# Two transformer layers on one core: K's projection moves to another bank, the exponentials stand back to back, and TensorE's program is written out for both layers

## The chip, the core and the metric

The kernel runs on one core of one Trainium2 chip. A core has a matrix engine (TensorE, in the profile PE, with its weight loads as PEld), VectorE (DVE), ScalarE (ACT), GpSimd (POOL) and SyncE (SP), which here issues nearly all transfers. Each engine runs its own instructions in its own order, and they wait for each other on semaphores. The metric is the time of one execution on the device in microseconds. One profiled execution gives the trace.

## What is computed

Two layers, one after the other, over `x` of 4 x 256 tokens and width 128. Each has self attention, cross attention over a context of 4 x 256 rows of width 96, and a gated feed-forward, each behind a layer norm and with a residual. Cut to what matters:

```python
h = layernorm(x, g1, b1)
x = attention(h, h, wq1, wk1, wv1, wo1, bo1) + x       # 16 heads of 64
h = layernorm(x, g2, b2)
x = attention(h, ctx, wq2, wk2, wv2, wo2, bo2) + x
h = layernorm(x, g3, b3)
a, gate = split(h @ w_ff1 + b_ff1, 2)                   # 512 each
x = (a * gelu(gate)) @ w_ff2 + b_ff2 + x

def attention(x, cond, wq, wk, wv, wo, bo):
    q, k, v = x @ wq, cond @ wk, cond @ wv
    p = softmax(q k^T / 8)                              # per batch and head, 256 x 256
    return (p v) @ wo + bo
```

## The kernel before, in words

The 1024 tokens are eight tiles of 128, in two halves `c` of four tiles (two batches each). The heads are taken in eight pairs of 128 columns. The projections of Q, K and V are products of fp32r numbers, each operand split into a high and a low part, so that one product is three matmuls (`product`, lines 480 to 493); a low part is what VectorE gets when it subtracts the high part, which ScalarE has written, from the bank.

An attention is a row of *visits*: visit (n, c) is half `c` of head pair `n`, with batches b = 2c and 2c + 1. What TensorE does in one of them is written by hand in `visit` (667 to 674):

- `score_visit` (618): score rows for the maxima of a later batch (`score_rows`, 543, into `score`); keys x queries of batch 2c (`score_keys`, 561, 12 matmuls) into banks 0 and 1 of `score_t`; `shift` (582), which adds minus the maxima; the same for batch 2c + 1 into banks 2 and 3; score rows of one more batch.
- `project_visit` (650): K and Q of the next pair for this half, K into the bank `pv` and Q into `proj` (`qk_bank`, 123). It waits for the last copy out of `pv` (`heads_out_done`).
- `turn_maxima` (573): the row maxima turned into bank 1 of `score_t`, after a wait for the exponential of batch 2c, which reads banks 0 and 1.
- `weigh_visit` (657): the half before this one is finished. `sum_keys` (591) sums the exponentials over the keys into bank 0, and `weigh` (602) multiplies them with V into `pv`. In between TensorE waits for `qk_lo_out`, the low part of K, which VectorE reads out of `pv`.

On ScalarE a visit (890) is: exponential of batch 2c, high part of K, high part of Q, the turned maxima, exponential of batch 2c + 1, and the copy of the weighed heads out of `pv` (`heads_out`, 884). On VectorE (1085): two `maxima` reductions, low part of K (`qk_low`, 1062), the reciprocal of the key sums (`invert`, 1078), low part of Q. On GpSimd (434): the halves of the exponentials added (`add_keys`, 414), the heads scaled, and the weights of a later pair split.

An attention has an opening (`begin_self` or `begin_cross`, 689 and 712: values, first K and Q, first scores, then visits 0 and 1 of the first pair), a loop on the device over pairs 1 to 6 of two visits each (744), and closing visits of the last pair without projections (747 to 753), in which the weighing waits for `heads_out_done` instead. Then come the output projection (`project_out`, 676) and the transposes of the next norm (`turn_norm`, 495). After both attentions comes the feed-forward (`project_up` 766, `project_down` 803). TensorE has one more loop on the device around all this, over the two layers (836); the other engines' programs are written out per layer.

The first norm (`norm_first`, 1029) takes the moments of all eight tiles, waiting for the second half of x in between, then does the root's steps for all of them at once (`norm_rstd`, 991), and then scales tile by tile (`norm_scaled`, 1017, line 1021).

## Time and profile before

| | |
|---|---|
| median of 3 runs | 637.61 us (636.6 to 638.91) |
| the profiled execution | 637.31 us |
| its span, first to last instruction | 635.5 us |
| granted clock of TensorE, mean | 0.992 |
| busy: TensorE / weight loads | 599.8 / 458.8 us |
| busy: VectorE / GpSimd / ScalarE | 441.5 / 334.3 / 317.8 us |
| chain that ended last, by engine | TensorE 91%, ScalarE 3%, VectorE 3%, issue 2%, transfers 1% |

The chain is followed back from the last instruction, at each step to what released it or to the instruction before it on its engine. "Issue" in it is time in which an engine waited for nothing that the profile shows. The ends of matmuls are modelled, so that a distance between two starts says more than a single duration.

### The profile page before, as it was taken

How to read it: one execution, taken by the hardware profiler on the slowest of the kernel's cores; microseconds unless marked ns; L12 is line 12 of the kernel's file. 1: busy time of each engine (PE TensorE's matmuls, PEld its weight loads, DVE VectorE, ACT ScalarE, POOL GpSimd, SP SyncE). 2: the span in 40 equal slices, each digit the busy share in tenths (PEclk: the TensorE clock that was granted, in tenths of full speed). 3: DMA queues.
4: the chain of work that ended last, by engine and by line, in shares of the span. 5: the costliest groups of instructions: out<-in, count | busy, mean ns of one | idle time of the engine just before them, and what ended most of it. 6: DMA issues, size and time to landing. Idle time of an engine off the chain costs nothing.

```text
span 635.5 us, 18284 instructions
## 1 busy us (share of the span) xinstructions
PE 599.8 (94%) x6877; PEld 458.8 (72%) x6877; DVE 441.5 (69%) x654; ACT 317.8 (50%) x481; POOL 334.3 (53%) x405
## 2 busy tenths in 40 slices
PE   3989999999989999999989999999998999999997
PEld 2767777769767777768866677777796777777786
DVE  6567788754767788754857777877467777877473
ACT  2555565550645565552445555555245555555242
POOL 6235656684265656684121566666632766665420
PEclk9999999999989999999989999999999899999999
DMA  5003443351003432351001144334300143223201
GB/s 182 18 18 93 114 117 86 80 147 30 18 18 92 121 86 70 79 159 26 2 3 34 34 113 117 101 83 111 108 9 26 35 114 85 66 74 86 66 8 35
DMA packets 67162, 45.44 MB, mean 72 GB/s; under 512 B 7408, under 2 KB 63728, under 8 KB 67120
## 3 DMA queue, kind: packets, MB, share of 16 engines
q1 hardware_dynamic: 65856, 44.07, 25.1%
q8 instruction: 28, 0.46, 0.3%
q10 hardware_dynamic: 1184, 0.41, 0.2%
q0 software_dynamic: 80, 0.39, 0.2%
q14 instruction: 14, 0.11, 0.1%
HBM read 10.76 MB, written 0.52 MB: 18 GB/s over the span
## 4 chain that ended last, share of the span: by engine, by line
PE 91%; ACT 3%; DVE 3%; issue 2%; DMA 1%; SPq 0%; DVEq 0%; ACTq 0%
PE pv L611 19%; PE score_t L568 14%; PE score L682 9%; PE score L553 7%; PE pv L484 6%; PE score_t L597 6%; PE score_t L484 6%; PE score_t L587 5%; PE proj L484 5%; PE score_t L489 3%; PE pv L489 2%; PE proj L489 2%; PE score_t L578 1%; ACT probs_t L876 1%; PE score L484 1%
## 5 line engine op out<-in xcount | busy, mean ns | idle before, releaser
L421 POOL TENSOR_TENSOR key_sum<-probs_t 128x512 f32<-128x512 f32 x128 | 164.0, 1283 | 140.9 <-ACT probs_t L876 140.9
L1075 DVE TENSOR_REDUCE neg_wide<-score 128x4 fp32r<-128x1024 f32 x128 | 156.9, 1226 | 69.9 <-PE score L553 67.8
L876 ACT ACTIVATE probs_t<-score_t 128x1024 f32<-128x1024 f32 x128 | 130.1, 1022 | 45.6 <-PE score_t L587 45.6
L1083 DVE RECIPROCAL inv_rows<-score_t 128x256 f32<-128x256 f32 x64 | 112.5, 1757 | 40.1 <-PE score_t L597 39.7
L611 PE MATMUL pv<-probs_t,v_pair 128*32 128x256 f32 x2048 | 123.6, 382 | 4.6
L611 PEld LDWEIGHTS pv<-probs_t,v_pair 128*32 128x32 f32 x2048 | 62.3, 109 | 50.3 <-issue 18.3
L431 POOL TENSOR_TENSOR heads_t<-heads_t,inv_wide 128x512 f32 (+1 forms) x64 | 82.3, 1286 | 24.0 <-DMA inv_wide<-inv_rows 21.0
L887 ACT ACTIVATE heads_t<-pv 128x512 f32 (+1 forms) x64 | 38.2, 597 | 103.9 <-PE pv L611 103.9
L568 PE MATMUL score_t<-q_hi,k_lo 64*128 64x256 f32 x512 | 78.4, 290 | 8.4 <-ACT probs_t L876 6.9
L568 PE MATMUL score_t<-q_hi,k_hi 64*128 64x256 f32 x512 | 76.5, 281 | 0.0
L568 PE MATMUL score_t<-q_lo,k_hi 64*128 64x256 f32 x512 | 76.2, 280 | 0.0
L868 ACT ACTIVATE k_hi<-pv 128x512 fp32r<-128x512 f32 x64 | 38.3, 598 | 62.5 <-PE pv L489 62.1
L553 PEld LDWEIGHTS score<-k_hi,q_hi 64*128 64x128 f32 x512 | 45.1, 188 | 29.7 <-issue 24.2
L1066 DVE SCALAR_TENSOR_TENSOR k_lo<-pv,k_hi 128x512 fp32r<-128x512 f32 x64 | 44.3, 692 | 28.8 <-ACT k_hi L868 28.8
L682 PEld LDWEIGHTS score<-wo_sb,heads_t 128*128 128x128 f32 x512 | 58.4, 192 | 4.1 <-issue 4.1
L553 PE MATMUL score<-k_hi,q_hi 64*128 64x256 f32 x512 | 60.0, 309 | 1.3 <-DVE neg_wide L1075 0.7
L682 PE MATMUL score<-wo_sb,heads_t 128*128 128x128 f32 x512 | 61.0, 277 | 0.0
L568 PEld LDWEIGHTS score_t<-q_hi,k_lo 64*128 64x128 f32 x512 | 52.3, 187 | 10.9 <-ACT probs_t L876 7.5
L587 PE MATMUL score_t<-max_rows,pick 64*128 64x512 f32 x256 | 53.9, 402 | 0.1
L568 PEld LDWEIGHTS score_t<-q_lo,k_hi 64*128 64x128 f32 x512 | 52.6, 188 | 1.9
L568 PEld LDWEIGHTS score_t<-q_hi,k_hi 64*128 64x128 f32 x512 | 52.6, 187 | 0.0
L411 POOL TENSOR_TENSOR x_sb<-x_sb,rows_all 128x128 f32<-128x128 f32 x48 | 21.6, 481 | 56.6 <-DVE xn L1021 56.6
(110 smaller groups left out, 914.2 us busy)
## 6 DMA issues: line engine op xcount, KB each, us to landing
v_pair<-v_sb SPq DMA_DIRECT2D x64, 256.0 KB, 2.7
inv_wide<-inv_rows SPq DMA_DIRECT2D x256, 64.0 KB, 2.0
wq_raw<-in_wq_dram SPq DMA_DIRECT2D x8, 256.0 KB, 3.8
wo_sb<-in_wo_dram SPq DMA_DIRECT2D x32, 64.0 KB, 2.0
wv_raw<-in_wv_self_dram SPq DMA_DIRECT2D x4, 256.0 KB, 4.0
wk_raw<-in_wk_self_dram SPq DMA_DIRECT2D x4, 256.0 KB, 4.8
w_up_raw<-in_w_up_dram SPq DMA_DIRECT2D x4, 256.0 KB, 3.2
wv_raw<-in_wv_cross_dram SPq DMA_DIRECT2D x4, 192.0 KB, 2.7
```

What stands on the lines that cost most here:

```text
L421: pool.tensor_tensor(key_sum[:, b], p[:, :, 0, :], p[:, :, 1, :], ALU.add).then_inc(key_summed, 1)
L431: pool.tensor_tensor(heads, heads, inv_wide[:, c].rearrange("p s (r q) -> p r s q", r=2), ALU.mult).then_inc(heads_scaled, 1)
L484: nc.tensor.matmul(out_ap, st, mv, start=(k == 0), stop=False, skip_group_check=True)
L489: return nc.tensor.matmul(out_ap, st, mv, start=False, stop=True, skip_group_check=True)
L553: m = nc.tensor.matmul(score_bank[hh][:, s * seq:(s + 1) * seq], qk_hi[0][heads_of(hh), qs], qk_hi[1][heads_of(hh), keys], start=True, sto ...
L568: m = nc.tensor.matmul(score_t_of(b, hh)[:, kt * seq:(kt + 1) * seq], k[heads_of(hh), keys], q[heads_of(hh), qs], start=(kt == 0 and part ...
L587: m = nc.tensor.matmul(to, pick[heads_of(hh), b % 2, :], rows, start=False, stop=True, skip_group_check=True)
L611: m = nc.tensor.matmul(pv_bank[32 * j:32 * (j + 1), r * seq:(r + 1) * seq], v_pair[:, b * seq_tiles + kt, at:at + 32], probs_t[:, b, hh, k ...
L682: m = nc.tensor.matmul(score_bank[c][:, j * P:(j + 1) * P], heads_t[:, i, t * P:(t + 1) * P], wo_sb[:, i, :], start=(i == 0 and j == 0), s ...
L876: nc.scalar.activation(probs_t[:, b].rearrange("p h k q -> p (h k q)"), score_t[:, (b % 2) * 1024:(b % 2 + 1) * 1024], ACT.Exp).then_inc(e ...
L1075: nc.vector.tensor_reduce(to, score[:].rearrange("p (h s k) -> p h s k", h=2, k=seq), AX.X, ALU.max, negate=True).then_inc(maxed, 1)
L1083: nc.vector.reciprocal(inv_rows[:, c, :], score_t_bank[0][:, 0:2 * P]).then_inc(inverted, 1)
```

## The change

1. `qk_bank` becomes [`proj`, bank 1 of `score_t`] in the pair loop; the first pair of an attention still uses [`proj`, `pv`] (`qk_bank_first`).
2. TensorE: `project_visit` waits for the exponential of batch 2c instead of the head copy. The maxima are turned into bank 3 instead of bank 1, behind the exponential of batch 2c + 1. The weighing waits for the head copy (in the first one of an attention for nothing) instead of the low part of K. The key scores of batch 2c wait for one exponential less, but for K's low part of the visit before; a wait for the other exponential stands ahead of the key scores of batch 2c + 1.
3. ScalarE: both exponentials of a visit come first, then K, Q and the maxima.
4. TensorE's loop over the layers is written out, in Python, instead of running on the device. The transposes of layer 1's first half norm move from the start of `begin_self` to before the last four down products of layer 0.
5. The first norm is done by halves: moments, root and scaling of half 0; then moments and root of half 1, whose scaling comes after the low part of half 0. TensorE waits for the constants of GpSimd (`rows_ready`) after the transposes of the context instead of before.

```diff
-        qk_bank = [proj_bank, pv_bank]
+        qk_bank_first = [proj_bank, pv_bank]
+        qk_bank = [proj_bank, score_t_bank[1]]
...
                 if not opening:
-                    pe.wait_ge(exped, step_n(n, 2 * c))
+                    pe.wait_ge(exped, step_n(n, 2 * c) - 1)
...
                 if not (opening or closing):
                     pe.wait_ge(rows_out, visit_n(n, c) + 1)
-                pe.wait_ge(qk_lo_out, proj_n(n, 2 * c + 2))
+                    pe.wait_ge(qk_lo_out, proj_n(n, 2 * c + 3))
+                else:
+                    pe.wait_ge(qk_lo_out, proj_n(n, 2 * c + 2))
...
+                if not opening:
+                    pe.wait_ge(exped, step_n(n, 2 * c))
                 score_keys(n, 2 * c + 1)
...
-            def project_visit(kind, n, c, first):
+            def project_visit(kind, n, c):
 
-                if not first:
-                    pe.wait_ge(heads_out_done, visit_n(n, c) - 1)
+                pe.wait_ge(exped, step_n(n, 2 * c) + 1)
                 project_qk(kind, n + 1, 2 * c)
                 project_qk(kind, n + 1, 2 * c + 1)
 
-            def weigh_visit(n, c, behind):
+            def weigh_visit(n, c, first=False):
 
                 pe.wait_ge(exped, step_n(n, 2 * c + 3))
                 sum_keys(n, c)
-                if behind == "projections":
-                    pe.wait_ge(qk_lo_out, proj_n(n, 2 * c + 7))
-                else:
+                if not first:
                     pe.wait_ge(heads_out_done, visit_n(n, c))
                 weigh(n, c)
...
-                pe.wait_ge(exped, step_n(n, 2 * c) + 1)
-                turn_maxima(*((n, 1) if c == 0 else (n + 1, 0)), 1)
+                pe.wait_ge(exped, step_n(n, 2 * c + 1) + 1)
+                turn_maxima(*((n, 1) if c == 0 else (n + 1, 0)), 3)
...
                 for f in range(hidden_tiles):
+                    if c == 1 and f == hidden_tiles - 1 and L + 1 < layers:
+                        pe.wait_ge(gate_done, L * (halves * hidden_tiles) + (halves * hidden_tiles - 1))
+                        turn_norm(L + 1, "self", 0)
                     pe.wait_ge(*gated(L, c * hidden_tiles + f))
...
+            pe.wait_ge(rows_ready, 4)
+            turn_norm(0, "self", 0)
-            with pe.Fori(0, layers) as L:
+            for L in range(layers):
...
                 exponentials(n, b, first)
+                exponentials(n, b + 1, first)
                 if projects:
                     qk_high(n + 1, 2 * c)
                     qk_high(n + 1, 2 * c + 1)
-                    maxima_out(*((n, 1) if c == 0 else (n + 1, 0)), 1)
-                exponentials(n, b + 1, first)
+                    maxima_out(*((n, 1) if c == 0 else (n + 1, 0)), 3)
...
                 dve.wait_ge(x_loaded[0], 16)
-                norm_moments(0, "self", 0, range(tiles))
-                norm_rstd(0, "self", 0, range(tiles))
-                for c in range(halves):
-                    norm_scaled(0, "self", c)
+                norm_rows(0, "self", 0)
+                dve.wait_ge(x_loaded[1], 16)
+                norm_moments(0, "self", 1)
+                norm_rstd(0, "self", 1)
...
                 norm_low(L, "self", 0)
                 if L == 0:
+                    norm_scaled(L, "self", 1)
```

## Rows read from the trace of the kernel before

**Rows 1.** The page, first part: busy time, share, instructions of each engine.
```profile
PE 599.8 (94%) x6877; PEld 458.8 (72%) x6877; DVE 441.5 (69%) x654; ACT 317.8 (50%) x481; POOL 334.3 (53%) x405
```

**Rows 2.** The chain in order of time (start, us, what), one visit's end.
```profile
79.58 0.57 PE score_t L597 x16
...
80.24 1.93 PE pv L611 x32
```

**Rows 3.** The chain in order of time, a closing visit.
```profile
133.31 0.65 PE score_t L597 x16
133.96 1.73 PE pv L611 x32
```

**Rows 4.** The timeline (start, us, engine, line), two visits of the pair loop.
```profile
76.81 1.02 ACT L876 ACTIVATE probs_t<-score_t 128x1024 f32<-128x1024 f32 x1 [0.72 <-PE score_t L587]
...
77.78 0.19 PEld L484 LDWEIGHTS pv<-h_hi,wp_lo 128*128 128x128 f32 x1
...
79.42 0.69 DVE L1066 SCALAR_TENSOR_TENSOR k_lo<-pv,k_hi 128x512 fp32r<-128x512 f32 x1 [0.29 <-ACT k_hi L868]
...
80.23 1.46 PEld L611 LDWEIGHTS pv<-probs_t,v_pair 128*32 128x32 f32 x32 [0.35 <-issue]
...
82.65 1.23 DVE L1075 TENSOR_REDUCE neg_wide<-score 128x4 fp32r<-128x1024 f32 x1
...
83.68 1.03 ACT L876 ACTIVATE probs_t<-score_t 128x1024 f32<-128x1024 f32 x1 [0.66 <-PE score_t L587]
...
84.16 0.46 PEld L553 LDWEIGHTS score<-k_hi,q_hi 64*128 64x128 f32 x4
...
84.76 0.19 PEld L484 LDWEIGHTS pv<-h_hi,wp_lo 128*128 128x128 f32 x1
```

**Rows 5.** The chain in order of time, opening of layer 0's self attention.
```profile
38.97 0.92 ACT probs_t L876
...
39.94 0.98 PE score_t L568 x12
...
44.78 0.15 PE score_t L578 x2
```

**Rows 6.** The chain in order of time, opening of layer 1's cross attention.
```profile
491.91 0.98 PE score_t L568 x12
...
497.69 0.12 PE score_t L578 x2
```

**Rows 7.** Windows there: length, busy us of PE, PEld, DVE, ACT, POOL; clock; DMA.
```profile
494.00:496.00 2.00, 2.00 (x13) 1.43 (x11) 1.11 (x2) 0.19 (x1) 1.92 (x2) 0.50 0.00 0
```

**Rows 8.** The chain in order of time, from layer 0 to layer 1.
```profile
321.71 2.21 issue
...
325.55 3.29 PE score_t L484 x8
...
332.27 0.44 PE score L499 x4
```

**Rows 9.** The timeline, VectorE's norm of the second half at that boundary.
```profile
326.79 0.86 DVE L984 BATCH_NORM_STATS2 stats<-x_sb 128x6 f32<-128x128 f32 x4
...
328.38 0.17 DVE L1001 TENSOR_SCALAR rstd<-var_eps 128x4 int32<-128x4 int32 x1
...
330.10 1.12 DVE L1021 TENSOR_SCALAR xn<-x_sb,mean_var,rstd 128x128 f32<-128x128 f32 x4
```

**Rows 10.** The timeline, the start: the first norm.
```profile
4.18 0.87 DVE L984 BATCH_NORM_STATS2 stats<-x_sb 128x6 f32<-128x128 f32 x4 [4.18 <-DMA x_sb<-in_x_dram]
...
8.01 1.26 POOL L373 TENSOR_TENSOR wv_lo<-wv_raw,wv_hi 128x512 fp32r<-128x512 f32 x1
8.06 1.24 DVE L1001 TENSOR_SCALAR rstd<-var_eps 128x8 int32<-128x8 int32 x1
...
12.27 3.04 DVE L1021 TENSOR_SCALAR xn<-x_sb,mean_var,rstd 128x128 f32<-128x128 f32 x8
...
14.43 0.78 ACT L853 ACTIVATE h_hi<-score,cols 128x512 fp32r<-128x512 f32 x1 [6.63 <-PE score L499]
```

More of the change, by code:

```diff
@@ L524, in project_v, with project_qk @@
                         product_low(*operands(j)).then_inc(v_made, 1)
-            def project_qk(kind, n, j, after=True):
+            def project_qk(kind, n, j, first=False):
                 which, c = which_of(j), j // 2
@@ L532, in project_qk @@
                     pe.wait_ge(pair_split, n * 2 + (1 + j + 1))
-                if after:
+                if not first:
                     pe.wait_ge(qk_lo_out, proj_n(n, j) - 1)
                 at = half_cols(c)
-                product(qk_bank[which], False, (s_hi[0:k_rows, at], s_lo[0:k_rows, at]),
+                product((qk_bank_first if first else qk_bank)[which], False, (s_hi[0:k_rows, at], s_lo[0:k_rows, at]),
                         (wp_hi[0:k_rows, which, :], wp_lo[0:k_rows, which, :])).then_inc(qk_made, 1)
@@ L697, in begin_self @@
                 pe.wait_ge(ctx_ready, halves)
-                project_qk(kind, first, K0, False)
+                project_qk(kind, first, K0, True)
                 turn_norm(L, kind, 1)
-                project_qk(kind, first, Q0, False)
+                project_qk(kind, first, Q0, True)
                 project_v(L, kind, range(6, 8))
@@ L706, in begin_self @@
                 pe.wait_ge(qk_lo_out, proj_n(first, Q0) + 1)
-                project_qk(kind, first, K1, False)
-                project_qk(kind, first, Q1, False)
+                project_qk(kind, first, K1, True)
+                project_qk(kind, first, Q1, True)
                 score_rows(first, 1)
@@ L716, in begin_cross @@
                 project_v(L, kind, range(0, 10))
-                project_qk(kind, first, K0, False)
+                project_qk(kind, first, K0, True)
                 pe.wait_ge(h_ready, ln_n(L, kind, 0) + 1)
-                project_qk(kind, first, Q0, False)
+                project_qk(kind, first, Q0, True)
                 turn_norm(L, kind, 1)
@@ L726, in begin_cross @@
                 pe.wait_ge(qk_lo_out, proj_n(first, Q0) + 1)
-                project_qk(kind, first, K1, False)
+                project_qk(kind, first, K1, True)
                 pe.wait_ge(h_ready, ln_n(L, kind, 1) + 1)
-                project_qk(kind, first, Q1, False)
+                project_qk(kind, first, Q1, True)
                 score_rows(first, 1)
@@ L748, in attention @@
                 score_visit(last, 0, (last, 2))
-                weigh_visit(last - 1, 1, "scores")
+                weigh_visit(last - 1, 1)
                 pe.wait_ge(exped, step_n(last, 2))
@@ L752, in attention @@
                 score_visit(last, 1, None)
-                weigh_visit(last, 0, "scores")
+                weigh_visit(last, 0)
                 pe.wait_ge(wo_loaded, (n + 1) * 128)
@@ L974, in _, with norm_moments @@
         def _(dve):
-            def norm_moments(L, kind, c, ts=None):
+            def norm_moments(L, kind, c):
                 base = ln_n(L, kind, c) * LN_LINKS
-                ts = half_tiles(c) if ts is None else ts
+                ts = half_tiles(c)
                 for t in ts:
-                    if ts == range(tiles) and t == tiles_half:
-                        dve.wait_ge(x_loaded[1], 16)
                     m = nc.vector.bn_stats(stats[:, t, :], x_sb[:, t, :])
@@ L989, in norm_moments, with norm_rstd @@
                 m.then_inc(ln_link, 1)
-            def norm_rstd(L, kind, c, ts=None):
+            def norm_rstd(L, kind, c):
                 base = ln_n(L, kind, c) * LN_LINKS
-                links = LN_LINKS if ts is not None else 0
-                ts = half_tiles(c) if ts is None else ts
+                ts = half_tiles(c)
                 h = slice(ts[0], ts[-1] + 1)
@@ L1060, in v_out, with qk_low @@
                     nc.vector.tensor_copy(v_part(j), v_bank(j)).then_inc(v_out_dve, 1)
-            def qk_low(n, j):
+            def qk_low(n, j, banks=qk_bank):
                 which, c = which_of(j), j // 2
                 dve.wait_ge(qk_hi_out, proj_n(n, j) + 1)
-                nc.vector.scalar_tensor_tensor(out=qk_lo[which][:, half_cols(c)], in0=qk_bank[which],
+                nc.vector.scalar_tensor_tensor(out=qk_lo[which][:, half_cols(c)], in0=banks[which],
                                                scalar=(scale, 1.0)[which],
```

45 lines of the change are left out of this document (22 added, 23 removed).

## Prediction

> **What bounds the kernel now.** The page comes first: TensorE is busy for 599.8 of 635.5 us, and nothing else is near it [rows 1]. So the question is not which engine to relieve, but where TensorE's own program waits or starts late. I read the chain of work in order of time, cut it into stages (start, opening of an attention, pair loop, closing, feed-forward, layer boundary), and looked for pieces longer than the same work elsewhere. Four places stand out.
>
> *In every visit* (half a head pair, about 6.93 us), the key sums and the weighing after them take 0.57 + 0.09 + 1.93 = 2.59 us, measured from 79.58 to 82.17 [rows 2]. In the closing visits, where the weighing waits for the copy of the heads instead of for K's low part, the same two groups take 0.65 + 1.73 = 2.38 us [rows 3]. The timeline names the difference: K's low part ends on VectorE at 79.42 + 0.69 = 80.11, and the weight load of the weighing comes at 80.23 [rows 4]. I took this distance for all 52 such weighings, and it is 0.12 or 0.13 us each time. K is read out of `pv`, and the weighing wants `pv`.
>
> *At the opening* of each attention the second visit's key scores start at 39.94, right behind the exponential of batch 1, whose part of the chain is 0.92 us, from 38.97 [rows 5].
>
> *At the layer boundary* the chain has 2.21 us in which TensorE waited for nothing, and then eight value products at 3.29 us, though the same eight take 1.85 us at full pace [rows 8] (eight times 0.23 us, the pitch of a 128x512 product elsewhere in the chain).
>
> *At the start* VectorE has half of x at 4.18, but the first xn comes at 12.27, and ScalarE writes h_hi at 14.43 [rows 10].
>
> **The change part by part.** All sums are against the profiled execution: 637.31 us, a span of 635.5 and 1.8 around it; the median of the three timed runs is 637.61, 0.3 above it.
>
> *(a) K's product into `score_t` bank 1; the weighing waits for the head copy alone.* The copy is done long before, so the closing form holds: 2.59 - 2.38 = 0.21, and by the weight loads 0.22. 52 x 0.22 = 11.4 us.
>
> *(b) The price of (a): K's product now waits for the exponential of batch 2c, which reads banks 0 and 1.* Before, the weight load of K comes at 77.78 in the one kind of visit and 84.76 in the other, the exponentials before them end at 76.81 + 1.02 = 77.83 and 83.68 + 1.03 = 84.71 [rows 4]. TensorE resumes 0.05 us after an exponential (39.89 to 39.94 [rows 5]), or 0.12 us if it is as after K's low part. So even visits lose 0.10 to 0.17, odd ones 0 to 0.07. With 28 of each: 2.8 to 6.7 us; I take 3.4, near the exponential's own latency, since it is an exponential that is waited for. Queued behind this wait are K, Q, the turned maxima, the sums and the weighing; nothing of TensorE's can pass it, and the readers of K and Q on ScalarE and VectorE move with it. Net of (a) and (b): 8.0 us. Ends: 4.7 and 11.4, and a little more than that if TensorE's waits, which no longer carry the layer's register, cost less (nothing shows such a cost; 0 to 2).
>
> *(c) The second exponential ahead of K and Q on ScalarE.* In even visits it runs 77.83 to 78.86. K's product, now begun at about 77.9, is ready for ScalarE 1.0 us after its weight load (before, K's low part came at 79.42, behind a high part of 0.60, so K was ready by 78.8 for a load at 77.78 [rows 4]), at 78.9. So K's reading is not later than (b) makes it: nothing. The turned maxima go to bank 3 and so wait for this exponential: 78.9, while Q's product, another 0.7, runs on: hidden. The added wait ahead of the second key scores is for the exponential of the visit before, done 3 us earlier: nothing. The wait for K's low part ahead of the next key scores: done 2 us earlier. GpSimd's second key sum can start some 2 us earlier, which takes pressure off it; VectorE's operations here read PSUM, and its maxima keep 1.23 us beside key sums on GpSimd.
>
> *(d) Openings.* The chain there is Q's high part, the maxima, then the exponential. The exponential now stands first; the key scores wait for the maxima alone and start at 38.97 + 0.05 = 39.02: 0.92 less, four times, 3.7 us. The two cross openings also have a stretch at a granted clock of 0.50, that is 1.2 GHz, right behind this gap [rows 7]: from the key scores to the turned maxima it takes 497.69 - 491.91 = 5.78 [rows 6] against 44.78 - 39.94 = 4.84 in a self opening [rows 5], about 0.9 more each. With the gap halved TensorE idles less in these openings than in the self openings, which hold the clock. I count it as gone: 1.8. Ends of (d): 1.8 and 5.5; I take 5.5.
>
> *(e) Layer boundary.* Written out, TensorE's program has no jump back there, so the 2.21 us [rows 8] go; and the four transposes stand before the last four down products. VectorE makes the xn that they need ahead of its last two gate products, so they don't wait, and ScalarE's h_hi (0.79) hides behind the last down products (0.90). The value products start at 322.05 (the down products end at 321.71, later by the transposes, 0.35 to 0.44) instead of 325.55: 3.5 us. If the clock then stays up, 1.44 + 0.4 more are saved by the turn of the second half, but a new wait ends last there: that half's norm, which follows the residual on VectorE. It took 326.79 to 331.22 [rows 9]; from 323.5, behind the residual and h_lo (0.7 each), it ends at 327.9, and TensorE would be there at 326.9. Its transposes end at 328.1 instead of 332.27 + 0.44 = 332.71 [rows 8]: 4.6 us. Ends 3.4 and 5.
>
> *(f) First norm by halves.* Statistics of half 0 end at 5.05, the aggregates of four tiles at 5.45. Then seven steps on 8 elements: 0.17 us each undisturbed, but here the rstd seed took 1.24, from 8.06 to 9.30, and ends with GpSimd's subtraction of 8.01 to 9.27 [rows 10]; the same line in layer 1 took 0.17 [rows 9]. Undisturbed the steps take 2.0 (there they end at 330.10), so xn starts at 7.6, not 12.27, ahead of GpSimd's subtraction. xn itself then meets it. h_hi came 2.16 after xn's start, hence at 9.8 without and up to 10.7 with a meeting. The value products start 3.8 to 4.7 earlier. What is late next is h_lo: VectorE does the whole second half's statistics and steps first (3.3 us, more where GpSimd's second subtraction stands in the way), and then the context's low part that the K product waits for. That costs up to 1. I take 3.7; ends 2.2 (only the missing wait for half 1 and its aggregates, with the steps as slow as before) and 4.7.
>
> By the Trainium skill (SBUF — State Buffer, Who interferes with whom) a VectorE operation with two SBUF inputs, or a scaling in a 2-port mode, and a GpSimd one exclude each other, and who comes first holds the port. By that rule the seed's 1.24 us was a lock, and the subtraction at 8.01 would now hold up xn for up to 1.3 us: (f) would be 3.4 with it.
>
> *Sum:* 8.0 + 5.5 + 4.6 + 3.7 = 21.8 us. 637.3 - 21.8 = 615.5 us.
>
> **The rivals.** *R1, the 0.22 us is not K's wait.* The weighing's late load might come from TensorE's own issue, as the trace says "issue" there. Against it: 52 equal distances to VectorE's end, and the closing form without it. Then (a) gives 0 and (b) costs 3.4: gain 13.8 - 3.4 = 10.4, 626.9 us.
>
> *R2, VectorE's loop takes over.* From the reciprocal through Q's low part to the maxima the chain has almost no slack: maxima end at 82.65 + 1.23 = 83.88, and the score rows behind them load at 84.16 [rows 4]. Take 0.22 away and 0.02 is left. If K's low part also comes 0.1 to 0.2 later, each visit is bound by VectorE, and (a) gives half at most: 13.8 + 2.3 to 5.7, so 618 to 621 us.
>
> *R3, slower than before.* K's product waits behind ScalarE. If an exponential ran late, because ScalarE is held by the head copy or the maxima before it, this would now stop TensorE where it stopped nobody. It becomes a loss from (21.8 + 3.4) / 56 = 0.45 us per visit; at 0.6 us the time is 646. For it: in even visits K's load already comes 0.05 us ahead of the exponential's end [rows 4]. Against: ScalarE is idle ahead of each of these exponentials.
>
> *R4, loops that jump.* The 2.21 us show what a jump back can cost. The pair loops keep theirs; now they lie elsewhere in a program twice as long. If both loops of layer 1 paid it at each of five jumps, 10 x 2.2 = 22 us would eat all: 637. Against: no jump of the 20 in the pair loops shows anything now. The Trainium skill (Runtime: NRT & Kernel Launch, Instruction fetch mechanics) says that a taken branch whose target is not in the present window of two pages waits for its fetch. By that rule R4 comes true where a body, at its new place, reaches over more than the window holds, and the loops of layer 0 say that theirs does not.
>
> **How the numbers follow.** My forecast 0.64; R1 0.12; R2 0.17; R3 0.05; R4 0.02; something in (d) to (f) that stays away counts within the forecast. The forecast's own terms span 4.7 to 13, 1.8 to 5.5, 3.4 to 5, 2.2 to 4.7: 12 to 28, all ends together; not all fall on one side, so 610 to 622. R2 lies inside; the range reaches out to R1, and no further, so that R3, R4 and the tails are left out: 609 to 628. Faster by over 0.3% (what a measurement of this kernel can tell from no change): 0.93; within: 0.02; slower: 0.05.
>
> **What the trace would show.** (a) key sums and weighing 2.38 together; (b) K's weight load 0.05 to 0.12 after an exponential's end in even visits, the visit at 6.73 to 6.8 on average; (c) two exponentials back to back; (d) the second key scores 0.9 earlier, no stretch at 0.50; (e) no gap at the boundary, a wait of the second half's transposes for xn of about 1 us; (f) h_hi at about 10. I would be wrong above all if K's load came later than 0.12 after the exponential, or if the weighing kept its gap.

## The result, and the profile after

The kernel after took 628.54 us (median of 4 runs, 628.27 to 628.79) beside 637.43 us for the kernel before on the same chip (4 runs, 636.6 to 638.91): ratio 0.9857, interval 0.9836 to 0.9878. The forecast was 615.5 us with a range from 609 to 628, so the time lies 0.5 us outside it: the change gained 9 us where 21.8 were summed. The profiled execution took 628.27 us with a span of 626.5, 9.0 less than the span before of 635.5.

The page of the kernel after: busy time of each engine, the share of the chain by engine, and the granted clock in 40 slices.

```profile
PE 597.2 (95%) x6877; PEld 459.3 (73%) x6877; DVE 437.9 (70%) x666; ACT 319.5 (51%) x481; POOL 332.4 (53%) x405
...
PEclk9999999999999999999999999999999999999999
...
PE 91%; DVE 3%; ACT 2%; issue 2%; DMA 1%; ACTq 0%
```

TensorE does the same work as in [rows 1]; only where it stands has changed. The stages tell more than the page. I took the time at which the weights of the key sums are loaded in each visit of both traces, and subtracted: that is how far the kernel after is ahead at that visit.

| Stage | forecast, us | gained, us |
|---|---|---|
| Start, with the opening of layer 0's self attention | 3.7 + 0.92 | 2.98 |
| Openings of both cross attentions | 1.8 each | 1.96 and 2.04 |
| Layer boundary, with the self opening behind it | 4.6 + 0.92 | 5.43 |
| The four pair loops, of 12 visits each | +8.0 | -0.98, -1.14, -1.11, -1.12 |
| Closings of the loops | in the 8.0 | +0.72 in all |
| End | 0 | +0.2 |
| Sum | 21.8 | 9.0 |

Everything outside the loops came nearly as forecast, but for the start. The pair loops, where 8.0 us were to be gained, lost 4.35. A visit of the loop, from one load of the key sums to that of the next visit, took 6.90 or 6.96 us before, by the kind of visit. After, it takes 6.95 us when it ends at a c = 1 visit and 7.10 when it ends at a c = 0 visit (c is the half of the batches; the c = 0 visits are the "even" ones of the prediction).

The chain of the kernel after, from the end of one visit and from that of the next (start, us, what):

```profile
77.08 0.57 PE score_t L598 x16
77.65 1.73 PE pv L612 x32
79.38 0.43 PE score L554 x4
79.90 0.97 PE score_t L569 x11
...
89.14 0.21 issue
89.35 0.72 PE score_t L485 x2
```

The key sums and the weighing stand together, 0.57 + 1.73 = 2.30, as part (a) said they would; in [rows 2] it was 2.59. So the gap was K's wait and it is gone. But two new gaps have come: between the score rows (L554) and the key scores (L569), and ahead of K's product (L485). The timeline of the same stretch names their neighbours (start, us, engine, line; in brackets the idle time before it):

```profile
83.95 0.38 PEld L598 LDWEIGHTS score_t<-key_sum,ones 128*32 128x32 f32 x16
84.31 1.53 PEld L612 LDWEIGHTS pv<-probs_t,v_pair 128*32 128x32 f32 x32
84.76 1.76 DVE L1085 RECIPROCAL inv_rows<-score_t 128x256 f32<-128x256 f32 x1 [0.20 <-PE score_t L598]
86.25 0.30 PEld L554 LDWEIGHTS score<-k_hi,q_hi 64*128 64x128 f32 x4 [0.41 <-issue]
86.73 0.19 PEld L569 LDWEIGHTS score_t<-q_hi,k_lo 64*128 64x128 f32 x2 [0.18 <-issue]
...
88.09 1.94 ACT L881 ACTIVATE probs_t<-score_t 128x1024 f32<-128x1024 f32 x2 [0.94 <-PE score_t L588]
...
89.35 0.19 PEld L485 LDWEIGHTS score_t<-h_hi,wp_lo 128*128 128x128 f32 x1 [0.41 <-issue]
```

The reciprocal ends at 84.76 + 1.76 = 86.52 and the key scores' weights load at 86.73, 0.21 behind it. The key scores write bank 0 of `score_t`, which the reciprocal reads: they wait for `inverted`. The last row is K's load: 88.09 is the first of two exponentials, which together end at 90.03, so the first ends at about 89.1, and K's weights load some 0.23 behind it. Over the whole loop, measured from the load of the key sums:

| Event, us behind the key sums' load | before | after |
|---|---|---|
| load of the weighing | 0.72 | 0.36 |
| reciprocal, begin and end | 0.81, 2.57 | 0.81, 2.57 |
| load of the first score rows | 2.60 | 2.30 |
| load of the key scores, c = 0 / c = 1 | 2.83 / 2.88 | 2.78 / 2.89 |
| load of K's product, c = 0 / c = 1 | 5.17 / 5.24 | 5.40 / 5.23 |

The third line carries 0.30 us of the gain, the fourth 0.05 at most: what was saved ahead of the weighing stands idle ahead of the key scores, and in the c = 0 visits K's product then comes 0.23 later than before. That is the whole loss. The experiments had to show whether the reciprocal sets the time of the key scores, and why TensorE resumes 0.2 to 0.3 us behind it when it resumed 0.05 behind an exponential in [rows 5].

TensorE's own list of instructions in the kernel after gives the candidate. Ahead of the first key scores, and ahead of K's product, in a c = 0 visit:

```
136 L626 REGISTER_ALU
137 L628 ISA [waits exped]
138 L630 REGISTER_ALU [waits inverted]
139 L631 REGISTER_ALU [waits rows_out]
140 L569 MATMUL score_t<-q_hi,k_lo 128x256 [waits qk_lo_out]
...
159 L533 ISA [waits exped]
160 L536 ISA [waits pair_split]
161 L485 MATMUL score_t<-h_hi,wp_lo 128x512 [waits qk_lo_out]
```

In a loop on the engine each wait's value is computed in a register, by an instruction of its own. The instruction that carries the wait for `inverted` is such a computation, and another stands between it and the product. Behind the exponential's wait stand the waits for `pair_split` and for `qk_lo_out`. They are long met, but each is issued only after the one ahead of it.

The trace records these instructions too. In this visit the reciprocal ends at 86.52, the instruction of L630 starts at 86.56, that of L631 at 86.65, and the key scores' load at 86.73. Ahead of K's product the instructions of L533 and L536 start at 89.15 and 89.26, and the load at 89.35. In a c = 1 visit three instructions, not two, stand ahead of the key scores: the wait for `inverted` has one of its own (L628), and the two register computations follow it. So one such instruction takes about 0.1 us behind a late wait, in each of the 24 visits of either kind.

### The profile page after: what moved, and what is told of

It reads as the page before. It is cut to its first block, busy times and chain, and to the rows that moved or that the text cites. A ratio compares the mean times of both kernels' runs of the same rounds, so it can differ in the third digit from the quotient of the medians.

```text
span 626.5 us, 18043 instructions
## 1 busy us (share of the span) xinstructions
PE 597.2 (95%) x6877; PEld 459.3 (73%) x6877; DVE 437.9 (70%) x666; ACT 319.5 (51%) x481; POOL 332.4 (53%) x405
## 4 chain that ended last, share of the span: by engine, by line
PE 91%; DVE 3%; ACT 2%; issue 2%; DMA 1%; ACTq 0%
PE pv L612 18%; PE score_t L569 16%; PE score_t L485 12%; PE score L684 10%; PE score L554 7%; PE score_t L598 6%; PE score_t L490 5%; PE score_t L588 5%; PE proj L485 5%; PE proj L490 2%; PE score_t L579 1%; PE score L485 1%; DVE neg_wide L1077 1%; PE proj L812 1%; PE pv L812 1%
## 5 line engine op out<-in xcount | busy, mean ns | idle before, releaser
L881 ACT ACTIVATE probs_t<-score_t 128x1024 f32<-128x1024 f32 x128 | 125.8, 1024 | 59.2 <-PE score_t L588 59.2
L612 PEld LDWEIGHTS pv<-probs_t,v_pair 128*32 128x32 f32 x2048 | 64.9, 110 | 33.4
L569 PE MATMUL score_t<-q_hi,k_lo 64*128 64x256 f32 x512 | 80.9, 303 | 7.6 <-ACT max_rows L886 3.4
L569 PE MATMUL score_t<-q_hi,k_hi 64*128 64x256 f32 x512 | 75.0, 279 | 0.0
L569 PE MATMUL score_t<-q_lo,k_hi 64*128 64x256 f32 x512 | 74.8, 278 | 0.0
L554 PEld LDWEIGHTS score<-k_hi,q_hi 64*128 64x128 f32 x512 | 43.9, 185 | 30.7 <-issue 23.8
L569 PEld LDWEIGHTS score_t<-q_hi,k_lo 64*128 64x128 f32 x512 | 50.8, 185 | 18.9 <-issue 18.4
L554 PE MATMUL score<-k_hi,q_hi 64*128 64x256 f32 x512 | 59.1, 306 | 2.0 <-DVE neg_wide L1077 1.5
L1068 DVE SCALAR_TENSOR_TENSOR k_lo<-score_t,k_hi 128x512 fp32r<-128x512 f32 x56 | 38.7, 692 | 23.3 <-ACT k_hi L873 23.3
L569 PEld LDWEIGHTS score_t<-q_lo,k_hi 64*128 64x128 f32 x512 | 51.3, 186 | 2.3
L569 PEld LDWEIGHTS score_t<-q_hi,k_hi 64*128 64x128 f32 x512 | 51.1, 186 | 0.0
L1068 DVE SCALAR_TENSOR_TENSOR q_lo<-proj,q_hi 128x512 fp32r<-128x512 f32 x64 | 41.0, 640 | 2.6 <-ACT q_hi L873 2.5
```

What stands on the lines that cost most here:

```text
L554: m = nc.tensor.matmul(score_bank[hh][:, s * seq:(s + 1) * seq], qk_hi[0][heads_of(hh), qs], qk_hi[1][heads_of(hh), keys], start=True, sto ...
L569: m = nc.tensor.matmul(score_t_of(b, hh)[:, kt * seq:(kt + 1) * seq], k[heads_of(hh), keys], q[heads_of(hh), qs], start=(kt == 0 and part ...
L612: m = nc.tensor.matmul(pv_bank[32 * j:32 * (j + 1), r * seq:(r + 1) * seq], v_pair[:, b * seq_tiles + kt, at:at + 32], probs_t[:, b, hh, k ...
L881: nc.scalar.activation(probs_t[:, b].rearrange("p h k q -> p (h k q)"), score_t[:, (b % 2) * 1024:(b % 2 + 1) * 1024], ACT.Exp).then_inc(e ...
L1068: nc.vector.scalar_tensor_tensor(out=qk_lo[which][:, half_cols(c)], in0=banks[which], scalar=(scale, 1.0)[which], in1=qk_hi[which][:, half ...
```

## The experiments

Theory T: key scores are bound by the reciprocal of bank 0, with the instructions queued behind its wait on top, and K's product by the exponential in the same way. Rivals: the kernel would have lost in the loops in any case through its new place or the written-out program (P); the weighing's gap never was worth anything (R1); VectorE's later steps, the maxima, bind (R2).

**Each part alone.** Three kernels, each with one part of the change. The first has the changed visits only (K's bank, the waits, the order on ScalarE): it is the kernel after with the first norm of before and with TensorE's layer loop and transposes as before. Of its edit one line is shown.

```diff
-            for L in range(layers):
+            with pe.Fori(0, layers) as L:
```

> The kernel before with the change to the visits alone (K into bank 1, both exponentials first, the moved waits); layer loop and first norm as before. Theory A, the reciprocal binds: the weighing comes 0.3 us earlier, but the key scores stay at their old place behind the reciprocal of the key sums, and K's product in the even visits waits 0.2 us more; the pair loops lose 4.3 us, the closing visits give 0.7 back, the four openings give 3.7 and the clock stretches of the cross openings about 2: 635 to 636 us. Theory B, the pair loops lose because TensorE's program is twice as long or lies elsewhere: here it is not, so the loops gain what I had predicted (8.0) and the openings come on top: 624 us.

It took 638.08 us (10 runs), ratio 1.0007, interval 0.999 to 1.0024. The loops lose as in the kernel after (6.96 and 7.10 us a visit), and the openings give it back. So the loss belongs to the visits' own edits, not to the program's place or length.

The second is the kernel before with TensorE's program written out and the moved transposes (cut).

```diff
-            with pe.Fori(0, layers) as L:
+            turn_norm(0, "self", 0)
+            for L in range(layers):
```

> The kernel before with TensorE's program written out for both layers and the transposes of layer 1's first norm moved into the down products; nothing else. Theory A: the layer boundary gains 4.6 us and the pair loops keep their 6.93 us: 632.8 to 633 us. Theory B (a longer program costs in the loops): visits of 7.0 us or more, 637 us or above.

It took 633.15 us (7 runs), ratio 0.9926, interval 0.9904 to 0.9948. Its loops are those of before (6.95 and 6.90), and the boundary gives 4.52 us. P falls with these two.

The third is the kernel before with the first norm by halves (cut).

```diff
+                if L == 0:
+                    norm_scaled(L, "self", 1)
```

> The kernel before with the first norm by halves alone (and the wait for the constants moved). Both theories: the first value product starts 2.6 us earlier and the first key scores 2.1 us earlier, as in the changed kernel: 635.4 us. It shows whether the three parts add up.

It took 635.62 us (10 runs), ratio 0.9957, interval 0.9938 to 0.9975; the first key sums come 2.03 us earlier. By medians the three parts give -0.5 + 4.4 + 2.0 = 5.9 of the 8.9 us, by their profiled spans 1.1 + 7.0 + 1.7 = 9.8 of 9.0. The two sums differ mostly by the second kernel, whose profiled execution was its fastest (630.33 us at a mean granted clock of 1.0, where its slowest took 634.61 at 0.992); more is said of the clock below.

**The reciprocal halved.** The kernel after, with the reciprocal over 128 of 256 columns. The other half of the inverses is left out: it is set to 1 once, at the start (not shown), so the output is wrong.

```diff
-                nc.vector.reciprocal(inv_rows[:, c, :], score_t_bank[0][:, 0:2 * P])
+                nc.vector.reciprocal(inv_rows[:, c, 0:P], score_t_bank[0][:, 0:P])
```

> The changed kernel with the reciprocal over 128 of its 256 columns (the second query tile's inverse stays 1, so the output is wrong). It ends some 0.85 us earlier. Theory A: the key scores then follow the score rows after 0.25 to 0.3 us instead of 0.48 and 0.59, each of some 52 visits is 0.2 to 0.3 us shorter: 613 to 618 us. If something else holds the key scores (bank 1 shared with K, ScalarE's order), the time stays at 628.

It took 612.82 us, ratio 0.9602, interval 0.9567 to 0.9636: 16 us less than the kernel after, for 0.8 us taken off the reciprocal of each visit. Its timeline:

```profile
82.20 0.38 PEld L599 LDWEIGHTS score_t<-key_sum,ones 128*32 128x32 f32 x16
...
83.01 0.96 DVE L1086 RECIPROCAL inv_rows<-score_t 128x128 f32<-128x128 f32 x1 [0.20 <-PE score_t L599]
...
84.73 0.19 PEld L570 LDWEIGHTS score_t<-q_hi,k_lo 64*128 64x128 f32 x2
```

The key scores load right behind the score rows, 84.73 - 82.20 = 2.53 behind the key sums, where 2.78 and 2.89 stood. The visits take 6.60 and 6.86 us. The reciprocal binds the key scores, and the maxima behind them bind nothing yet. This run shortens VectorE's whole loop as well, so it doesn't by itself tell the wait for bank 0 from a VectorE that is late everywhere; the bank experiment below does.

**The same in the kernel before**, with the same part left out.

```diff
-                nc.vector.reciprocal(inv_rows[:, c, :], score_t_bank[0][:, 0:2 * P])
+                nc.vector.reciprocal(inv_rows[:, c, 0:P], score_t_bank[0][:, 0:P])
```

> The kernel before with the reciprocal over 128 of its 256 columns (the second query tile's inverse stays 1, so the output is wrong). Before, the key scores loaded 0.23 and 0.28 us after the score rows, and the row chain alone needs 0.23. If the reciprocal bound nothing there, or 0.05 us in every second visit, the time falls by 0 to 2 us: 635.5 to 637.5. If it bound before as it does after, by 0.3 us in each visit: 622 us.

It took 634.13 us beside 638.06, ratio 0.9944, interval 0.9925 to 0.9963: 3.6 us, more than the 0 to 2 expected. The key scores load at 2.82 and 2.81. The c = 1 visits are 0.08 shorter, 2.0 us in all, and the c = 0 visits 0.01. The closings, which the expectation did not count, are 0.45 shorter each, 1.8 us in all. So the reciprocal bound the c = 1 visits already before the change, and the c = 0 visits were 0.04 us from it. There was next to no slack for part (a) to use.

**The weighing waits for K again.**

```diff
                     pe.wait_ge(heads_out_done, visit_n(n, c))
+                if behind:
+                    pe.wait_ge(qk_lo_out, proj_n(n, 2 * c + 7))
                 weigh(n, c)
```

> The changed kernel with the old wait put back: the weighing waits for K's low part again, though K no longer lies in pv. Theory A (the 0.3 us that the weighing gains stand idle ahead of the key scores, behind the reciprocal): the weighing comes 0.3 us later, the key scores at most 0.1: 628 to 631 us. If the gain of the weighing were real and something else lost the time, 52 x 0.3 = 15 us come on top: 643 us.

The gap came back in full, the time hardly moved: 630.11 us, ratio 0.987, interval 0.9833 to 0.9907, a span of 628.5. Against the kernel after that is 0.8 us more by the ratios, 1.6 by the medians and 2.0 by the spans, and 52 gaps of 0.3 would be over 15.

```profile
84.24 0.38 PEld L598 LDWEIGHTS score_t<-key_sum,ones 128*32 128x32 f32 x16
...
84.98 1.46 PEld L612 LDWEIGHTS pv<-probs_t,v_pair 128*32 128x32 f32 x32 [0.36 <-issue]
...
85.05 1.76 DVE L1087 RECIPROCAL inv_rows<-score_t 128x256 f32<-128x256 f32 x1 [0.20 <-PE score_t L598]
...
87.07 0.19 PEld L569 LDWEIGHTS score_t<-q_hi,k_lo 64*128 64x128 f32 x2
```

The weighing loads at 84.98 - 84.24 = 0.74 and the key scores at 87.07 - 84.24 = 2.83. Whether the 0.3 us lie ahead of the weighing or ahead of the key scores is nearly all that part (a) decides, as long as the reciprocal ends at 2.57.

**The wait for the reciprocal last.** The same four waits in another order: `inverted` is now the last ahead of the key scores.

```diff
-                if values is None:
-                    pe.wait_ge(inverted, visit_n(n, c) - 1)
                 if not (opening or closing):
...
                     pe.wait_ge(qk_lo_out, proj_n(n, 2 * c + 2))
+                if values is None:
+                    pe.wait_ge(inverted, visit_n(n, c) - 1)
```

> The changed kernel with the same waits ahead of the first key scores, but the one for the reciprocal last of them. Now register instructions of the later waits stand behind it in TensorE's queue. Theory A with its price for them: the key scores load 0.05 to 0.1 us after the reciprocal's end instead of 0.21 and 0.32, some 0.15 to 0.25 us in each of 50 visits: 616 to 621 us. If the distance of 0.21 to 0.32 is the semaphore's own way from VectorE, or the time of the load, nothing changes: 628 us.

It took 619.59 us, ratio 0.9708, interval 0.9674 to 0.9742: 9 us less than the kernel after, for two lines in another place.

```profile
82.89 0.38 PEld L598 LDWEIGHTS score_t<-key_sum,ones 128*32 128x32 f32 x16
...
83.70 1.76 DVE L1085 RECIPROCAL inv_rows<-score_t 128x256 f32<-128x256 f32 x1 [0.20 <-PE score_t L598]
...
85.51 0.19 PEld L569 LDWEIGHTS score_t<-q_hi,k_lo 64*128 64x128 f32 x2
```

The reciprocal ends at 83.70 + 1.76 = 85.46 and the key scores load at 85.51, 0.05 behind it; in c = 1 visits it is 0.12. The visits take 6.76 and 6.93 us. In c = 0 visits the product itself now carries the wait for `inverted`, and in c = 1 visits one wait instruction ahead of it; the register instructions are done while TensorE still waits.

**The exponential's wait last**, ahead of K's product.

```diff
                     pe.wait_ge(qk_lo_out, proj_n(n, j) - 1)
+                if then is not None:
+                    pe.wait_ge(*then)
...
-                pe.wait_ge(exped, step_n(n, 2 * c) + 1)
-                project_qk(kind, n + 1, 2 * c)
+                project_qk(kind, n + 1, 2 * c, False, (exped, step_n(n, 2 * c) + 1))
```

> The changed kernel with the wait for the exponential last ahead of K's product, behind those for the split weights and for K's low part. In the even visits K's load came 0.24 us after the exponential's end, in the odd ones 0.06, where no register instruction stood behind the wait. Theory A: the even ones go to 0.06 as well, 24 x 0.18 = 4.3 us: 624 us; less if the time is then lost ahead of the turned maxima. Otherwise 628 us.

It took 624.66 us, ratio 0.9789, interval 0.9755 to 0.9823: 3.9 us less. K's load in c = 0 visits stands 0.05 behind the exponential instead of 0.23. The c = 1 visits went the other way: there the product used to carry the exponential's wait, and now an instruction of its own carries it, so that the distance grew from 0.05 to 0.11.

**The key sums in bank 2.** The pair loop's key sums go to bank 2 of `score_t`, so the reciprocal no longer stands ahead of the first key scores, which write bank 0; it stands ahead of the second. The reciprocal reads bank 2 (not shown), and the wait for the exponential that reads bank 0 no longer stands ahead of these key sums.

```diff
-                        m = nc.tensor.matmul(score_t_bank[0][32 * j:32 * (j + 1), r * P:(r + 1) * P], ones[:],
+                        m = nc.tensor.matmul(score_t_bank[to_bank][32 * j:32 * (j + 1), r * P:(r + 1) * P], ones[:],
...
+                if values is None and not closing:
+                    pe.wait_ge(inverted, visit_n(n, c) - 1)
                 score_keys(n, 2 * c + 1)
```

> The changed kernel with the key sums of the pair loop in bank 2 of score_t instead of bank 0 (its exponential is done by then), so that the wait for the reciprocal stands ahead of the second key scores, 1 us later, and nothing is left out. Theory A: the first key scores follow the score rows at once; even visits are then held by the exponential ahead of K's product, which comes as much earlier: 613 to 618 us, near the run with half a reciprocal. Otherwise 628 us.

It took 613.84 us, ratio 0.9621, interval 0.9587 to 0.9654. With a reciprocal of full length, the key scores load at 2.53, exactly as with half of it, and the visits take 6.59 and 6.86. So what bound was the wait for bank 0, and not a VectorE that is late as a whole: R2 falls.

**Both.** Key sums in bank 2, and the exponential's wait last (the two diffs above).

> Key sums in bank 2 and the wait for the exponential last ahead of K's product, together. In the even visits K's load came 0.24 us after the exponential's end and 0.27 us later than in the odd ones; 24 x 0.18 to 0.27: 4.3 to 6.5 us less than the 613.8 of the key sums in bank 2 alone, 607.5 to 609.5 us.

It took 610.61 us (608.71 to 610.89), ratio 0.956, interval 0.954 to 0.958, with a span of 609.1: 27 us less than the kernel before, 18 less than the kernel after, and the best of all that ran. Its visits take 6.65 and 6.68 us.

```profile
82.00 0.38 PEld L600 LDWEIGHTS score_t<-key_sum,ones 128*32 128x32 f32 x16
...
82.81 1.76 DVE L1089 RECIPROCAL inv_rows<-score_t 128x256 f32<-128x256 f32 x1 [0.19 <-PE score_t L600]
84.30 0.30 PEld L556 LDWEIGHTS score<-k_hi,q_hi 64*128 64x128 f32 x4 [0.41 <-issue]
...
84.53 0.19 PEld L571 LDWEIGHTS score_t<-q_hi,k_lo 64*128 64x128 f32 x2
...
85.89 1.94 ACT L885 ACTIVATE probs_t<-score_t 128x1024 f32<-128x1024 f32 x2 [0.69 <-PE score_t L590]
...
86.97 0.19 PEld L485 LDWEIGHTS score_t<-h_hi,wp_lo 128*128 128x128 f32 x1 [0.23 <-ACT probs_t L885]
```

The key scores load at 84.53, when the reciprocal, which ends at 84.57, is not yet done: nothing waits for it. K's load is now put down to the exponential, with 0.23 us of the weight port idle, as TensorE arrives before ScalarE is done.

**The pair loops written out.** If the computations behind the waits cost the time, a program without registers has fewer instructions there.

```diff
-                with pe.Fori(1, pairs - 1) as i:
+                for i in range(1, pairs - 1):
```

> The changed kernel with TensorE's pair loops written out too, so that no register instruction is left in its program; no wait moves. Theory A with the register instructions as the distance behind a wait: key scores 0.05 us behind the reciprocal, K 0.06 behind the exponential, 0.3 to 0.4 us less in each visit: 612 to 617 us. If the order of the waits itself matters and not the register instructions: 628 us, or more if a longer program costs something.

It took 616.03 us (615.14 to 616.63), ratio 0.9658, interval 0.9642 to 0.9674.

```profile
82.47 1.76 DVE L1085 RECIPROCAL inv_rows<-score_t 128x256 f32<-128x256 f32 x1 [0.20 <-PE score_t L598]
...
84.30 0.21 PEld L569 LDWEIGHTS score_t<-q_hi,k_lo 64*128 64x128 f32 x2
```

The reciprocal ends at 84.23 and the key scores load 0.07 behind it; K's product follows the exponential by 0.05. Here no wait was moved and no bank changed, and 12.5 us went with the loop and its registers. The trace now has no instruction between either wait and its product. K's load comes 0.31 us earlier in c = 0 visits and 0.24 in c = 1 visits, and the visits are 0.31 and 0.24 shorter, so the loop's jumps need no part in the 12.5 us: in the kernel after each taken one lasts 0.21 to 0.25 us, and TensorE multiplies meanwhile.

**All three.** Bank 2, the exponential's wait last, and the pair loops written out.

> All together: key sums in bank 2, the exponential's wait last, pair loops written out. TensorE then has its own instructions and the 0.06 us behind the exponential: 605 to 609 us. If nothing more comes from the loops than the two moves of waits gave: 608 to 609.

It took 612.57 us (611.99 to 613.38), ratio 0.9605, interval 0.9589 to 0.9621, and so it is not better than the version without the written-out loops. Its c = 0 visits take 6.72 us instead of 6.68, and its span is 1.1 us longer. The trace shows where: K's load stands 0.11 us behind the exponential there, where it stood 0.05 with the loop, since the exponential's wait now has an instruction of its own (L538) ahead of the product, as in c = 1 visits. So a program without registers isn't free of the cost. What counts is whether the product itself carries the late wait.

## Why the prediction was wrong, point by point

**(a), the step that failed.** "The closing form holds: 2.59 - 2.38 = 0.21." The gap was K's wait and it went (R1 is refuted, and putting the wait back brought the gap back). It was even 0.30 us a visit and not 0.22, since the closing form that it was measured by loads its weighing at 0.41 to 0.44 behind the key sums and not at 0.36. But the step priced the gap and not what ends last behind it. The prediction asked that question of VectorE's later work, in R2, and not of the wait that was already there ahead of the key scores. A reciprocal of 1.76 us begins 0.81 behind the key sums and ends at 2.57, and the key scores loaded at 2.83 and 2.88. With the 0.05 us that TensorE takes behind an exponential this would look like a slack of 0.21 and 0.26; the true distances, 0.22 in one kind of visit and 0.33 in the other, leave 0.04 and nothing. So 11.4 us became about 0. The closings gained 0.72 us in four, and they are bound by the reciprocal as well: the key scores of their first visit load at 2.63, 0.07 behind its end, with no instruction in between, where 2.82 stood before. With the changed visits alone, which keep the layer loop's registers there, they load at 2.78, 0.22 behind, and the four closings gain 0.13.

**(b), the second that failed.** "Even visits lose 0.10 to 0.17." They lose 0.23: K's load, which stood 0.05 ahead of the exponential's end, stands 0.23 behind it, by the same queue of instructions. A load later than 0.12 was the first sign of being wrong that the prediction named. The odd ones lose nothing, as taken. In two visits that is 0.22 us, and 24 such pairs make 5.3; 4.35 are left in the trace, since some 0.04 a pair come back between K's load and the next key sums. The row that I took for this distance was that of an opening [rows 5]. What is queued behind a wait differs from place to place, and I hadn't looked at it.

**The end of (b).** "A little more than that if TensorE's waits, which no longer carry the layer's register, cost less (nothing shows such a cost; 0 to 2)." That was the right term, sized by the wrong place. Between the kernels it gave some 0.6 us, in the closings. The cost itself lies in every wait of the loop that ends late, where the pair loop keeps its registers.

**(c)** held: the exponentials run back to back (one group of 1.94 us above), and K's reading came no later by it.

**(d)** held in its first part. The openings of the kernel after, and of the cross attention (the chain, start, us, what):

```profile
36.58 0.27 ACT max_rows L886
...
36.95 0.98 PE score_t L569 x12
...
178.24 0.28 ACT max_rows L886
...
178.60 0.98 PE score_t L569 x12
...
183.47 0.13 PE score_t L579 x2
```

The exponential is out of the chain [rows 5], and the cross opening takes 183.47 - 178.60 = 4.87 us at full clock instead of the 5.78 of [rows 6]. The gain is 0.87 in a self opening, 1.96 and 2.04 in the cross ones. The clock's share of it, 1.8 in two openings, can't be laid to part (d): in its profiled execution the kernel with the written-out program alone keeps the exponential in its opening and did not fall either. Its chain:

```profile
181.16 0.92 ACT probs_t L879
...
182.12 0.98 PE score_t L568 x9
...
187.00 0.12 PE score_t L578 x2
```

From the key scores to the turned maxima that is 187.00 - 182.12 = 4.88 us. The change as a whole did end the falls, as the last section shows; to which part they are due is open.

**(e)** held, 4.6 us. The chain of the kernel after at the boundary:

```profile
314.75 2.69 PE proj L812 x24
317.43 0.44 PE score L500 x4
317.87 0.89 PE proj L812 x8
318.76 2.08 PE score_t L485 x8
...
324.18 0.77 PE score L500 x4
```

The transposes stand before the last down products, the products of 3.29 us [rows 8] take 2.08, and the last four transposes end at 324.95 instead of 332.71: 7.76 us, of which 3.20 were gained before. Of the forecast wait of about 1 us for xn only 0.33 came, the 0.77 of the last line less the 0.44 of before. The 2.21 us of "issue" are gone with the loop, and the kernel with the changed visits alone, which keeps the loop, keeps them. That they are the jump's is in the trace of the kernel before, by the branch instructions of the layer loop (line 836) and of the pair loops (line 744; number, and shortest, middle and longest in ns):

```profile
L836 PEldq COMPARE_BRANCH  x2: 74/1694/3313, 320.4 to 629.7; - x2
L744 PEldq COMPARE_BRANCH  x24: 76/208/236, 60.0 to 582.2; - x24
```

The branch back over a layer takes 3.31 us, from 320.4 to 323.7, while the last products end at 321.71; the branches back over a pair take 0.21 to 0.24. The kernel with the changed visits alone also shows that this gap need not cost the clock, as its eight products take 2.11 us behind it:

```profile
321.92 2.26 issue
...
325.81 2.11 PE score_t L485 x8
```

The Trainium skill (Runtime: NRT & Kernel Launch, Instruction fetch mechanics) lets a taken branch wait for its fetch where the target lies outside the present window. By that rule a jump back over a long body can pay where one over a short body does not, and the traces agree: the branch of the layer loop took 3.31 us, and the taken branches of the pair loops took 0.21 to 0.25 in the longer program too. R4 is refuted.

**(f)** was right in place and sized too large: 2.1 us, and 2.0 in the kernel with this part alone, where 3.7 was taken; the lower end was 2.2. The start in the timeline of the kernel after:

```profile
5.77 0.17 DVE L1003 TENSOR_SCALAR rstd<-var_eps 128x4 int32<-128x4 int32 x1
...
7.50 3.80 DVE L1023 TENSOR_SCALAR xn<-x_sb,mean_var,rstd 128x128 f32<-128x128 f32 x4
...
8.06 1.26 POOL L374 TENSOR_TENSOR wv_lo<-wv_raw,wv_hi 128x512 fp32r<-128x512 f32 x1
...
9.95 1.26 POOL L374 TENSOR_TENSOR wv_lo<-wv_raw,wv_hi 128x512 fp32r<-128x512 f32 x1
...
11.93 0.78 ACT L858 ACTIVATE h_hi<-score,cols 128x512 fp32r<-128x512 f32 x1 [4.10 <-PE score L500]
```

The steps run at 0.17 us and xn begins at 7.50, as the prediction had it (7.6). But the four xn meet both of GpSimd's subtractions, not one, and take 3.80 us where undisturbed ones took 1.12 [rows 9]: h_hi comes at 11.93, where the prediction had up to 10.7. 3.80 - 1.12 = 2.68 is close to 2 x 1.26 = 2.52. By the Trainium skill (SBUF — State Buffer, Who interferes with whom) such operations of VectorE and GpSimd exclude each other, and the trace agrees. The first value product loads at 12.76, 2.58 earlier than before, and 0.46 us of that are lost again where the V products wait for h_lo, at a load that stands at 16.28; 2.1 are left.

The count of the meetings is not all that failed. In the kernel with the pair loops written out, whose program is the same up to here, xn kept clear of GpSimd and GpSimd came late instead:

```profile
7.86 1.12 DVE L1023 TENSOR_SCALAR xn<-x_sb,mean_var,rstd 128x128 f32<-128x128 f32 x4
...
9.61 0.78 ACT L858 ACTIVATE h_hi<-score,cols 128x512 fp32r<-128x512 f32 x1 [1.47 <-PE score L500]
...
10.58 1.26 POOL L374 TENSOR_TENSOR wv_lo<-wv_raw,wv_hi 128x512 fp32r<-128x512 f32 x1
```

h_hi stands at 9.61, but the first value product needs wv_lo too, which ends at 11.84, and it loads at 11.95. So the 2.3 us by which h_hi came earlier were worth 0.8 at the product (12.76 - 11.95). The prediction followed h_hi alone and had no term for wv_lo.

**R2** came nearest. VectorE's reciprocal did take over, but at the key scores and not at the maxima. R2 gave half of (a) at most and so 618 to 621 us; (a) gave nothing. **R3** didn't come about: no exponential was late at K by 0.45 us.

The loss beside the forecast, in terms of it: (a) and (b) together 8.0 forecast, -4.35 + 0.72 = -3.6 measured, so 11.6 us less; (f) 1.6 less; of the other terms, none misses by over 0.3.

## What to carry to other kernels

When a wait is taken off an engine, look up which wait further down its program ends next and how far behind its release the engine resumed there: in this kernel nearly all of the 0.30 us taken off in one place was paid 2 us later. Put the wait that ends last as the last ahead of its instruction, since what is queued behind it (computed wait values, waits long met) runs only after it, and see in the trace that the instruction itself carries that wait. And ask of each bank who reads it last: another bank for a 1.76 us reader gave 14.7 us, more than the whole change did.

## What the runs showed of the hardware that I had not expected

How long TensorE's weight load stands behind the end of what it waited for depends on what is queued between, and the trace calls it "issue" or gives it no name at all. The distances, each the mean over the loop's visits of its kind:

| Between the late wait and the product | us behind the release |
|---|---|
| nothing, the product carries the wait (inverted last, c = 0; exponential last, c = 0; pair loops written out) | 0.05 to 0.07 |
| one instruction, which carries the wait (inverted last, c = 1; exponential last, c = 1, with bank 2 too; all three, both kinds) | 0.11 to 0.12 |
| two instructions, the first of which carries the wait (the kernel after: key scores c = 0, K's product c = 0) | 0.22, 0.23 |
| three instructions, the first of which carries the wait (the kernel after: key scores c = 1) | 0.33 |

It makes no difference in these rows whether an instruction computes a register or only waits. In waits that end early the same instructions cost nothing that I could see.

The granted clock's fall to 0.50, that is 1.2 GHz, comes and goes between executions behind nearly the same idle time. Behind 2.21 us of "issue" at the boundary the kernel before had it [rows 8], and the one with the changed visits, behind 2.26, didn't; at the cross opening the kernel before had it [rows 7] and the one with the written-out program didn't. One profiled execution can't say what such a stretch is worth. The mean granted clock of all runs says more: 0.987 to 0.997 for the kernel before, 0.987 to 0.994 with the first norm alone, 0.992 to 1.0 with the written-out program alone, 0.993 to 1.0 with the changed visits alone, and 0.999 or 1.0 in every run of the kernel after and of the eight kernels made from it by the later edits. So each of the two larger parts took some of the falls away, and only both together took them all.
